# A graph transformer layer on one core: the sort's side jobs, its merges and the turning of its keys moved

## The diff under test

Four things, in five constants and a few lines:

- Peeks fall due every 12 quarters instead of 17, and `KMAX_AT` comes 20 quarters after the last one's nominal place instead of 8: at 224 instead of 297.
- The merge of m = 4 stops after 7 of 10 stages, that of m = 5 after 6 of 10, and that of m = 6 runs 4 stages instead of 3. In all the sort has 6 stages less.
- The table of column numbers is made in two pieces. The first holds 5 of 128 turned columns of each of the 8 groups, 40 numbers per partition, which covers the first round's 34; it signals `tabs` 1. The rest signals 2, the row numbers 3. SP and POOL start on `tabs` 1, and SP waits for `tabs` 2 only after it has issued the first round's four index copies.
- The sorted keys are turned at step 37 of the attention loop instead of step 26.

```diff
-MERGE_DOWN_TO = {6: 7, 7: 8}
+MERGE_DOWN_TO = {4: 3, 5: 4, 6: 6, 7: 8}
-PEEK_FROM, PEEK, PEEK_LEAD = 7, 17, 20
-KMAX_AT = PEEK * (NPAIR - 1 - PEEK_FROM) + 8
+PEEK_FROM, PEEK, PEEK_LEAD = 7, 12, 20
+KMAX_AT = PEEK * (NPAIR - 1 - PEEK_FROM) + 20
-KEYS_AT = 26
+KEYS_AT = 37
+FIRST_ROWS = (NB + 7) // 8
@@ sync
-            sp.wait_ge(s["tabs"], 2)
+            sp.wait_ge(s["tabs"], 1)
             sp.sem_inc(s["freed"], ROUND - LAG)
-            sp.wait_ge(s["duerow"], 16)
...
             for part in range(len(IDX_PARTS)):
                 indices(0, part)
+            sp.wait_ge(s["tabs"], 2)
+            sp.wait_ge(s["duerow"], 16)
@@ gpsimd
-            g.wait_ge(s["tabs"], 2)
+            g.wait_ge(s["tabs"], 1)
@@ vector
             spare = cur[1]
-            for h in range(2):
-                step(nc.vector.tensor_copy(spare[:, h * 512:(h + 1) * 512], bank[2 + h][:, :]))
+            keys_f = spare[:, :].rearrange("q (b p) -> q b p", b=8)
             keys_i = spare[:, :].bitcast(I32).rearrange("q (b p) -> q b p", b=8)
-            nc.vector.tensor_scalar(col_of[:, :].rearrange("q (p b) -> q b p", b=8), keys_i, (1 << COLBITS) - 1, None,
-                                    ALU.bitwise_and).then_inc(s["tabs"], 1)
+            col_b = col_of[:, :].rearrange("q (p b) -> q b p", b=8)
+            for lo, hi in ((0, FIRST_ROWS), (FIRST_ROWS, 128)):
+                for h in range(2):
+                    step(nc.vector.tensor_copy(keys_f[:, h * 4:(h + 1) * 4, lo:hi],
+                                               bank[2 + h][:, :].rearrange("q (b p) -> q b p", b=4)[:, :, lo:hi]))
+                nc.vector.tensor_scalar(col_b[:, :, lo:hi], keys_i[:, :, lo:hi], (1 << COLBITS) - 1, None,
+                                        ALU.bitwise_and).then_inc(s["tabs"], 1)
...
-            v.wait_ge(s["tabs"], 2)
+            v.wait_ge(s["tabs"], 3)
```

## The computation

```python
xn = _layernorm(x)
# graph part: h = norm * (xn @ W.T + bias); agg[rows] += h[cols]; norm * (agg + h)
# attention part: softmax of the keys over all nodes, linear attention, a gelu/sigmoid gate
x = x + gnn(xn, src, dst) + mix(xn)
# feed-forward part: only the nodes with the largest router weights get y = gelu(z w1 + b1) w2 + b2
x = x + ffn(_layernorm(x))
```

## Where the time went without the edit

| | us |
|---|---|
| median of 3 runs | 1470.78 |
| the profiled execution, its own time | 1470.94 |
| its span in the profile | 1469.2 |
| POOL busy on 782 gathers (L413) | 752.2, 962 ns each |
| PE, DVE, POOL, ACT busy | 1139.8, 1026.5, 802.4, 373.1 |

### Profiler output for the unedited kernel

How to read it: one execution, slowest core, us unless ns; L and a number is a source line. 1 busy time by engine, 2 the same in 40 slices (tenths; PEclk the granted TensorE clock), 3 DMA queues, 4 the chain that set the end, 5 groups by cost and what they waited for, 6 DMA issues and landing times.

```text
span 1469.2 us, 30205 instructions
## 1 busy us (share of the span) xinstructions
PE 1139.8 (78%) x6508; PEld 834.0 (57%) x6509; DVE 1026.5 (70%) x3612; ACT 373.1 (25%) x1168; POOL 802.4 (55%) x851
## 2 busy tenths in 40 slices
PE   0587977889996888888888888878888888778843
PEld 0476866668874555555555555555556555455533
DVE  8999799999415666666666666656666666656667
ACT  6832444456540111111111111111111111111100
POOL 0000000245267777777777777777777777777700
PEclk9688988899998999999999999999999999999975
DMA  9000300123343433344434443444444443344305
GB/s 233 15 2 2 114 1 0 43 82 102 93 150 110 120 110 117 117 118 117 118 118 117 117 117 111 119 119 118 118 118 118 118 119 115 113 117 118 111 11 175
DMA packets 87692, 148.71 MB, mean 101 GB/s; under 512 B 30959, under 2 KB 59983, under 8 KB 87019
## 3 DMA queue, kind: packets, MB, share of 16 engines
q0 software_dynamic: 37536, 102.55, 23.8%
q1 hardware_dynamic: 28554, 24.55, 6.2%
q10 hardware_dynamic: 21554, 21.05, 4.9%
HBM read 132.83 MB, written 12.80 MB: 99 GB/s over the span
## 4 chain that ended last, share of the span: by engine, by line
PE 27%; DVE 25%; POOL 17%; issue 15%; DMA 5%; SPq 3%; ACT 3%; DVEq 3%; POOLq 1%; ACTq 0%
POOL gath L413 17%; PE bank L797 5%; PE bank L835 5%; PE bank L845 4%; DMA gath<-table,idx_stage 3%; DVE onehot L1190 3%; PE bank L734 3%; PE bank L726 3%; DVE big_t L946 3%; DVE keyA L991 2%; DVE keyB L991 2%; SPq L347 2%; DVE keyA L990 2%; DVE keyB L990 2%; PE bank L718 1%
## 5 line engine op out<-in xcount | busy, mean ns | idle before, releaser
L413 POOL DMA_INDIRECT gath<-table,idx_stage x782 | 752.2, 962 | 271.3 <-issue 235.4
L1190 DVE TENSOR_SCALAR onehot<-iota_b,row_of,minus_row 128x128 bf16 x978 | 277.9, 333 | 205.3 <-issue 133.3
L797 PE MATMUL bank<-gath,onehot 128*128 x978 | 299.6, 391 | 147.3 <-SPq L346 70.5
L797 PEld LDWEIGHTS bank<-gath,onehot 128*128 x978 | 93.8, 96 | 348.9 <-DVE onehot L1190 176.3
L835 PE MATMUL bank<-vv,w_sb 128*128 128x125 f32 x1600 | 200.3, 286 | 1.1 <-ACT vv L577 1.1
L397 POOL TENSOR_TENSOR parts<-h_s,parts 125x256 f16<-125x256 f32 x50 | 45.1, 906 | 279.8 <-ACT parts L522 279.6
L835 PEld LDWEIGHTS bank<-vv,w_sb 128*128 128x128 f32 x1600 | 193.5, 201 | 3.2 <-ACT vv L577 1.7
L591 ACT ACTIVATE WT<-bank,norm 125x256 f32<-125x256 f32 x50 | 23.7, 473 | 666.2 <-PE bank L804 666.2
L845 PE MATMUL bank<-w_sb,keyB 128*125 128x256 f32 x800 | 180.9, 379 | 0.0
L845 PEld LDWEIGHTS bank<-w_sb,keyB 128*125 128x125 f32 x800 | 146.3, 188 | 19.7
L583 ACT ACTIVATE keyB<-bank,b_sb 128x125 f32<-128x125 f32 x400 | 113.0, 366 | 161.7 <-PE bank L835 148.4
(11 more groups left out here) (264 smaller groups left out, 1533.5 us busy)
## 6 DMA issues: line engine op xcount, KB each, us to landing
gath<-table,idx_stage POOLq DMA_INDIRECT x782, 2.8
onehot<-in_x ACTq DMA_DIRECT2D x50, 125.0 KB
parts<-table ACTq DMA_DIRECT2D x50, 125.0 KB
h_s<-in_x ACTq DMA_DIRECT2D x50, 125.0 KB
big_g<-in_x SPq DMA_DIRECT2D x5, 1120.0 KB
table<-parts SPq DMA_DIRECT2D x50, 112.0 KB
out<-big_g SPq DMA_DIRECT2D x10, 560.0 KB
w_sb<-in_L_ffn_w SPq DMA_DIRECT2D x2, 1024.0 KB
```

Source lines behind the costliest of these rows:

```text
L413: g.indirect_dma_start(out=gath[:, j, :], out_offset=None, in_=table[:, :], in_offset=bass.IndirectOffsetOnAxis(ap=idx_stage[:, j:j + 1], ...
L797: last = t.matmul(bank[0][:, 0:PART], onehot_g[:, hot_slots, u * 128:(u + 1) * 128].rearrange("p a r -> p (a r)"), gath_g[:, slots, u * PA ...
L1190: last = nc.vector.tensor_scalar(onehot_g[:, slots, u * 128:(u + 1) * 128].rearrange("p a r -> p (a r)"), iota_b[:, :], row_of[:, bass.ds( ...
```

## Timing with the edit

New time over old: 0.9893, so faster.

| | before | after |
|---|---|---|
| median | 1470.43 us (4 runs, 1468.47 to 1473.66) | 1454.04 us (4 runs, 1452.41 to 1455.57) |
| the profiled execution, its own time | 1470.94 | 1452.41 |
| its span | 1469.2 | 1450.7 |

The ratio is 0.9893, with an interval of 0.9872 to 0.9913. The steps came out as written up to the turning of the keys; the last one was longer.

A forecast was written before the change was run, and what follows sets the result against it. POOL's gathers were taken to bound the kernel: the 29th gather 13.9 us earlier plus 5.0 us of full-ring waits gave 18.9 us, 1470.94 to 1452.0 us. Range for 8 in 10: 1446 to 1459.

The forecast's parts named there:

- the 29th gather and the ring: POOL's gathers: a microsecond counts only if it moves the 29th gather (13.9 us earlier) or removes full-ring waits (5.0 us).
- The ring's waits: POOL's waits for a slot in a full ring, beyond the usual 0.30 us pause: 5.0 us, all expected to go.
- The rival at 1446: In the windows PE, not POOL, sets the pace, so the whole 24.7 us come through: 1446 us; chance 5%.
- Peeks pull the loop: Gate stage: denser peeks bring the first main to 250.9, 25.5 us earlier, and the attention loop to 279.4, 24.7 us earlier.
- The rival in which PE stays at the lower of its two levels: Gate stage: short peek waits keep PE at its lower clock, first gather near 425, time 1493 us; chance 4%.
- Stages beside splits at 1.82: DVE before the loop: ten sort stages beside POOL's splits at 1.82 us each plus a 3.35 us frame, 21.6 us.
- The rival by which the loop starts when PE is ready: Attention loop start: stages cheaper than 1.82 us, loop at 274.4, keys turned at 378.4, time 1447 us; chance 10%.
- The sort is in time, the turning doesn't wait: Step 37: the sort ends at 376, PE turns the keys at 383.4, so no new wait on PE.
- The rival with the late sort: Sort's end at 385 to 388, so PE waits at step 37: 1454 to 1457 us; chance 10%.
- The last term: From the turning of the keys to the first gather: 0.9 + 0.65 + 3.9 us, first gather at 388.8, 8.0 us earlier.
- The three small instructions: Making the first column numbers, before the first gather: 0.5 to 2.1 us together, taken as 0.65.
- the end's stretch: From the last gather to the kernel's end: 72 us, as before.

The follow-up runs named there:

- e1: Kernel before with only the peeks every 12 quarters and KMAX_AT 224: 1467.06 us, ratio 0.9984.
- e3: Kernel before with only the shorter merges: 1472.96 us, ratio 1.0011.
- e4: Kernel before with only the first column numbers signalled alone (two-piece table): 1469.82 us, ratio 0.9995.
- e2: Kernel before with only the keys turned at step 37 instead of 26: 1481.65 us, ratio 1.0070.
- e7: Changed kernel with the keys turned at step 34 instead of 37: 1445.42 us, ratio to before 0.9833.
- e9: Changed kernel with KMAX_AT 212 instead of 224 and the keys turned at step 36: 1446.19 us, ratio to before 0.9837.
- e10: Changed kernel with POOL's 50 splits over 8 of 256 columns, leaving out most of the table's lower halves: 1444.71 us, ratio to before 0.9838.
- e6: Changed kernel with the sort's six stages put back (full merges): 1455.50 us, ratio to before 0.9901.
- e5: Changed kernel with the column table made whole again, in one piece: 1456.71 us, ratio to before 0.9905.
- e11: Changed kernel where DVE waits for the first round's four index copies before copying the rest of the keys: 1453.10 us, ratio to before 0.9893.
- e12: Changed kernel with KMAX_AT 212, keys turned at step 36, and DVE's remaining key copies held until the first round's index copies: 1444.45 us, ratio to before 0.9840.

## Afterwards

### Why the prediction was right

**What counts is the 29th gather and the ring.** Shown. In the table the time from the 29th gather to the last is 958.6 us in before, and 959.1, 959.6 and 959.5 in e1, e3 and e4, the kernels whose 29th gather still waits for `vdone`. It is 952.0 to 956.9 in the other nine. The ring's waits appear in those four and in none of the nine. The prediction had 5.0 us for it, and 4.6 came (4.8 with what the gathers themselves differ by). The scatter of 952.0 to 956.9 among the nine is in the gathers' own time, 723.6 to 728.4 us in sum; their pauses are 229.4 to 229.5 in each.

**PE doesn't set the windows.** The rival at 1446 falls with e2, whose first window starts 1.4 us earlier than before and whose last gather comes 9.1 us later, 13.4 less about what the ring's waits were; and with e7 and e9, in which PE starts the windows 4.7 us apart and the last gathers are 0.8 us apart. e1 can't decide it: there PE loses its early loop in the wait for the sort and begins the windows when it did before.

**Peeks pull the loop.** The first main was forecast for 250.9 and came at 251.94 (250.97 in e1); `kmax` within 0.2 us. The date is right, since it was worked out from DVE's pace; the remark that the 25.5 us were "about the waits that go" is not. Waits for peeks gave 15.0 us, the higher clock of PE's own work 9.6. The rival in which PE stays at the lower of its two levels falls: `keys` still took 3.63 and 3.70 us behind waits of 2.3 and 2.7 us, but only a few times, and the stretch's clock rose to 0.93.

**Stages beside splits at 1.82.** Forecast 21.6 us for ten and a frame, measured 21.2; and e10 shows that it is the splits. The parts are a little different: 1.74 us for a stage and 3.85 for the frame, in which the sign turn took 1.26 us instead of 0.75. The transposes stayed at 1.25. The rival by which the loop starts when PE is ready was wrong for this kernel, and e9 shows its state made by another edit.

**The sort is in time, the turning doesn't wait.** Right: 376.4, then 7 us until 383.43. e6 shows what the six stages were for, and that the price of keeping them is small: 0.92 us of wait. The rival with the late sort had put PE's wait at 1.6 to 4.6 us; that needed slower stages than there were.

**The last term was mis-sized.** From the turning to the first gather I had 5.4 us and it took 7.1. The three small instructions are right: `tabs` 1 leads to SP's copies at 385.24, 1.8 us behind the turning, against 1.55. The way from SP's copies to the first gather was taken from the trace of before alone, 3.82. The runs show that this was toward the low end of something that scatters: 3.61 to 5.06, on average 4.2, in five kernels with one table (before, e1, e2, e3, e5), and 4.60 to 5.31, on average 4.9, in the eight with two pieces. From the turning to the first gather it is 9.75 on average in those five and 6.75 in these eight; in the two pairs of kernels that differ in nothing else the difference is 2.6 us (before and e4) and 2.4 us (e5 and the changed kernel). So the edit is worth 2.4 to 3.0 us and not the 3.6 of the sum. The ranges of the two families overlap, and why the way is longer on average behind the small pieces stays open: e11 took away the copies behind them, and it stayed at 4.66, in e12 at 5.16; the landings (e11) put all of it into the last part of the first index copy.

**Put together:** 12.1 + 4.8 = 16.9 instead of 18.9, and 1.6 us from the end's stretch, which I had taken as constant. That stretch scatters from 70.6 to 74.6 us over the thirteen traces without order, so it is luck that it filled the gap in the profiled execution. Against the median, 1454.04, the 2.0 us that are missing are about the 1.8 us of this last term. One thing the sum didn't have: the wait of 4.9 us before the loop was expected, but that the clock is lower behind it was not priced. It was so before, too, behind a wait of 4.3 us, and so nearly fell out of the difference (last section).

**Why the parts don't add.** Alone, peeks, merges and columns each bring something earlier to an engine that then waits for something else: the sort, PE's step, `vdone`. Step 37 alone removes the waits for `vdone` and the ring but moves the gathers back 19 us. The peeks pay for step 37; step 37 makes room for the sort to be late; the other two trim what is then last. Peeks and step 37 without the other two weren't run. By e5 and e6 the other two bring 2.6 and 0.3 us at the 29th gather, so my estimate for the pair is 12.1 - 2.9 = 9.2 us there and the ring's 4.6.

### What to carry to other kernels

Find the event from which the rest is paced (here the 29th of 782 gathers), list everything it waits for with its time, and value each edit by how far it moves the latest of these: four edits whose medians alone lay at -3.3 to +11.3 us made -16.4 together. A step whose wait for one thing went should be moved again afterwards, since its best place has changed: with nearly the same loop, step 34 instead of 37 gave another 8.6 us. A short way through several queues should be taken from more than one trace, if there is one. And an edit that removes short waits of TensorE may bring more than the waits: here 9.6 us on top of 15.0.

### What the runs showed of the hardware

- A wait of TensorE cost more than its length. In the changed kernel PE waits 4.89 us before the attention loop; the granted clock is 0.70 over the loop's first 10 us, and the first operation takes 2.07 us. In e10 the wait is 0.21 us, the clock 1.00, the same operation 1.13. From there to the turning it took 104.0 and 100.8 us. In e9 and e12, without a wait before the loop, it was 100.2 and (less the wait for the sort) 99.7 for 36 steps, 102.0 and 101.6 with one more at 1.85. But e11 and e2, with waits of 4.16 and 3.64 us, took 102.5 and 102.3 (clock over the first 10 us 0.85 in e11). So from 0.3 to 3 us followed from the wait besides the wait itself, most where the clock stayed low longest.
- `keys` went from 1.91 to 3.63 and 3.70 us, nearly the ratio of its two levels (2.4 and 1.2 GHz), after waits of 2.3 and 2.7 us in stretches where PE was otherwise busy; after a wait of 0.2 us it took 1.96. The length of the one wait doesn't decide it alone: in the kernel before it took 3.36 us behind a wait of 0.57 us (at 263.84) and 1.95 behind one of 0.91 (at 203.94).
- VectorE's min and max of 128x512 took 0.69 us alone and 1.04 to 1.18 beside GpSimd's subtraction of 125x256. Beside the subtraction of 125x8 they stayed at 0.69. The sign turn of 128x1024 took 0.75 and, beside the wide subtraction, 1.26; the transposes of 128x1024 took 1.25 in both.
- GpSimd's gathers took 1.28 to 1.74 us instead of 0.95 beside VectorE's integer operations over 984 and 1024 elements per partition (e11, e12), against 962 ns on average over all 782 (the page has the same mean before and after).
